# A message-passing GNN kernel: adjacency and weights loaded turned, permutations as transposes, one-hop stacking, prep steps placed anew

## The diff under test

- The host hands adj over with rows and columns exchanged, and w1 and w2 turned; TensorE's transposes of the weights go.
- VectorE no longer counts degrees: one instruction writes the nonzero pattern `nzT`, and TensorE's key step counts over it and adds each node's own key as a column of PSUM.
- The products of x and adj with `perm`, and that of `hsum` with the identity, are marked `is_transpose`. The product for the index of the output rows uses bf16 halves.
- `ustack` is written straight from `parts` by one DMA for each block of 32 rows, six for each turn, each counted for the quad that first needs it; the two-step way over DRAM goes.
- A quad of layer 0 waits for those takes that it uses, not for all of its graph.
- SyncE evaluates the branch on the overflow flag before it waits for the last stores, not after.
- All tables that place prep, uv, message and norm steps have new numbers.

```diff
-BLOCKS = [*range(0, NODES, 32), *range(16, NODES - 16, 32)]
-EVEN = NODES // 32
+BLOCKS = [0, 16, 32, 48, 80, 96]
 BLOCK_OF = [next(n for n, r in enumerate(BLOCKS) if r <= lo and hi <= r + 32) for lo, hi in WINDOWS]
+BLOCK_QUAD = [min(t // 4 for t in range(TILES) if BLOCK_OF[t] == n) for n in range(len(BLOCKS))]
+QUAD_BLOCKS = [16 * BLOCK_QUAD.count(q) for q in range(QUADS)]
...
-UV_AT = [-6, -2, 1, 3, 6, 9, 11, 15, 17, 20, 24, 26, 29, 33, 34, 39]
-REST_AT = [-6, -2, 1, 3, 6, 9, 11, 15, 17, 20, 24, 26, 29, 33, 36, 39]
-MID_AT = [-5, -1, 1, 3, 6, 9, 14, 16, 17, 21, 24, 26, 29, 33, 36, 39]
-LO_AT = [-5, -1, 1, 3, 6, 9, 14, 16, 17, 21, 24, 26, 29, 33, 36, 39]
-MSG_AT = [5, 9, 13, 15, 17, 20, 23, 26, 29, 32, 35, 38, 41, 44, 47]
-DONE_AT = [5, 9, 13, 15, 17, 20, 23, 26, 29, 32, 35, 38, 41, 44, 47]
-HSUM_AT = [6, 9, 14, 15, 17, 22, 23, 27, 30, 33, 36, 39, 42, 44]
+UV_AT = [-6, -4, 1, 2, 6, 8, 12, 15, 16, 20, 23, 26, 29, 31, 34, 39]
+REST_AT = [-6, -4, 1, 2, 6, 8, 12, 15, 17, 20, 24, 25, 29, 31, 36, 39]
+MID_AT = [-3, -1, 1, 3, 6, 8, 14, 17, 19, 22, 25, 26, 30, 32, 36, 39]
+LO_AT = [-7, -3, 2, 2, 6, 8, 14, 15, 16, 22, 23, 25, 30, 30, 38, 38]
+MSG_AT = [5, 9, 12, 15, 18, 20, 23, 26, 29, 33, 35, 38, 42, 44, 47]
...
 GROUP_OF = [c for c, graphs in enumerate(GROUPS) for g in graphs]
 TAKES = [(0, 3), (3, 6), (6, 11)]
+ENDS = [sum(r * c for r, c in REGIONS[:n]) for n in range(len(REGIONS) + 1)]
+QUAD_TAKES = [[i for i, (a, b) in enumerate(TAKES) if ENDS[a] < 512 * q + 512 and ENDS[b] > 512 * q] for q in range(QUADS)]
 PLACE = dict(
-    dve_deg=[-16, -13, 3, 27], pe_key=[-16, -14, 7, 31], dve_place=[-14, -13, 7, 31],
-    pe_xT=[-15, -9, 10, 37], act_xT=[-15, 0, 10, 38],
-    pe_adj1=[-15, -9, 9, 36], act_adj1=[-15, -7, 8, 33],
-    pe_adj2=[-14, -1, 12, 37], act_adj2=[-12, -2, 11, 37], pool_adj=[-2, 6, 12, 44],
-    dve_nz=[-12, -8, 12, 37], pe_rank=[-10, 2, 13, 41], dve_rank=[-12, -3, 14, 42],
-    pe_rowsum=[6, 12, 27, 50], act_rowsum=[6, 11, 28, 50], pool_base=[6, 19, 29, 52],
-    pe_index=[33, 42, 53, 63], dve_index=[34, 41, 51, 63],
-    dve_take0=[-11, -2, 3, 14, 18, 18, 48, 58],
-    dve_take1=[-11, -10, 5, 6, 19, 34, 42, 60],
-    dve_take2=[-11, -9, 11, 12, 25, 31, 49, 59],
-    pe_value=[4, 10, 16, 24, 36, 46, 58, 69],
-    dve_W=[1, 8, 17, 21, 34, 46, 58, 69],
+    dve_nzT=[-14, -13, 2, 24],
+    pe_key=[-16, -9, 7, 28],
+    dve_place=[-14, -12, 7, 27],
+    pe_xT=[-16, -6, 11, 38],
+    act_xT=[-13, 1, 9, 35],
+    pe_adj1=[-16, -2, 9, 31],
+    act_adj1=[-14, -7, 8, 32],
+    pe_adj2=[-15, -2, 10, 37],
+    act_adj2=[-13, -6, 11, 37],
+    pool_adj=[-3, 0, 14, 42],
+    dve_nz=[-13, -5, 12, 38],
+    pe_rank=[-9, 1, 14, 42],
+    dve_rank=[-11, -3, 13, 40],
+    pe_rowsum=[5, 14, 26, 48],
+    act_rowsum=[5, 13, 26, 49],
+    pool_base=[8, 22, 29, 49],
+    pe_index=[33, 42, 51, 64],
+    dve_index=[31, 41, 52, 67],
+    dve_take0=[-10, -4, -3, 13, 17, 18, 46, 61],
+    dve_take1=[-9, -9, 4, 5, 18, 32, 42, 60],
+    dve_take2=[-8, -10, 11, 11, 22, 31, 49, 60],
+    pe_value=[4, 7, 16, 19, 34, 43, 56, 70],
+    dve_W=[3, 7, 16, 21, 31, 41, 58, 70],
 )
-W1_AT, W2_AT = -15, -2
 WARM_FIRST = 30
 WARM_AT = {-16: 12, -14: 4, -13: 4}
 NORMS = [(0, 1), (2, 3), (4, 5), (6,), (7,)]
 NORM_AT = dict(
-    dve_stats=[50, 72, 88, 95, 100], act_root=[51, 75, 92, 96, 99], dve_rstd=[52, 80, 88, 99, 104],
-    dve_out=[56, 84, 94, 102, 104], pool_store=[60, 87, 95, 99, 99])
+    dve_stats=[45, 71, 89, 94, 101],
+    act_root=[52, 78, 92, 99, 104],
+    dve_rstd=[53, 83, 89, 102, 106],
+    dve_out=[55, 84, 98, 102, 107],
+    pool_store=[60, 90, 96, 99, 100],
...
                     sp.wait_ge(z_done, QUADS * (TURN[TURNS[k][0] - HOLD, TURNS[k][1]] + 1))
-                sp.dma_start(bounce[s].rearrange("(i p) d -> i p d", p=3), parts[:, s, :, 0:D]).then_inc(spilled[s], 16)
-                sp.wait_ge(spilled[s], 16 * (use + (s >= UNSTACKED)))
-                odd = bounce[s][3 * 16:3 * (NODES - 16), :]
-                sp.dma_start(ustack[0:96, s, 0:EVEN, :], bounce[s].rearrange("(b k) d -> k b d", k=96)).then_inc(stacked[s], 16)
-                sp.dma_start(ustack[0:96, s, EVEN:, :], odd.rearrange("(b k) d -> k b d", k=96)).then_inc(stacked[s], 16)
+                for n, r in enumerate(BLOCKS):
+                    sp.dma_start(ustack[0:96, s, n, :], parts[r:r + 32, s, :, 0:D]).then_inc(stacked[s][BLOCK_QUAD[n]], 16)
...
             with sp.If(overflow(sp) > 0):
+                sp.wait_ge(stored, 16 * GRAPHS)
                 for b in range(GRAPHS):
                     general(b)
                 sp.wait_ge(g_stored, 16 * GRAPHS)
...
-                pe.wait_ge(diag_ok, all_of.stop)
+                pe.wait_ge(nzT_ok, c + 1)
                 claim("PA", ("key", c))
-                mm(PA[:, 0:columns], onesb, degdiag[:, all_of, :], start=True, stop=False)
+                mm(PA[:, 0:columns], onesb, nzT[:, all_of, :], start=True, stop=False)
                 ties = tiediag.rearrange("p (a i) -> p a i", a=1).broadcast_to((128, len(GROUPS[c]), 128))
-                mm(PA[:, 0:columns], onesb, ties, start=False, stop=True).then_inc(written["PA"], 1)
+                mm(PA[:, 0:columns], onesb, ties, start=False, stop=True)
+                for i, g in enumerate(GROUPS[c]):
+                    own = PA[:, columns + i:columns + i + 1]
+                    mm(own, nzT[:, g, :], onesb[:, 0:1], start=False, stop=False, skip_group_check=True)
+                    last = mm(own, tiediag, onesb[:, 0:1], start=False, stop=True, skip_group_check=True)
+                last.then_inc(written["PA"], 1)
...
-                    last = mm(PB[:, 128 * i:128 * i + 128], adj_in[:, g, :], perm[:, g, :], start=True, stop=True)
+                    last = mm(PB[:, 128 * i:128 * i + 128], adj_in[:, g, :], perm[:, g, :], start=True, stop=True, is_transpose=True)
...
-                    last = mm(PB[:, 128 * i:128 * i + 128], perm[:, g, :], adj1[:, g, :], start=True, stop=True)
+                    last = mm(PB[:, 128 * i:128 * i + 128], adj1[:, g, :], perm[:, g, :], start=True, stop=True, is_transpose=True)
...
-                    if k >= UNSTACKED:
-                        pe.wait_ge(stacked[s], 32 * (g // HOLD + (s >= UNSTACKED)))
-                    if l == 0:
-                        pe.wait_ge(take_ok, len(TAKES) * (g + 1))
+                if l == 0:
+                    pe.wait_ge(take_ok, take_count(g, QUAD_TAKES[q]))
                 if k:
                     pe.wait_ge(m_ok[q], k)
                     if q < SPLIT_QUADS:
                         pe.wait_ge(mrest_ok[q], k)
...
-                    mm(PM[:, 0:128], hsum[:, g, :], ident, start=True, stop=False)
+                    mm(PM[:, 0:128], hsum[:, g, :], ident, start=True, stop=False, is_transpose=True)
...
-            def deg_step(c):
+            def nzT_step(c):
                 all_of, _ = span(c)
                 dve.wait_ge(adj_loaded[load_of[all_of.stop - 1]], 16)
-                for g in GROUPS[c]:
-                    last = V.tensor_scalar(junk[:, 0, g, :], adj_in[:, g, :], 0.0, None, ALU.not_equal, ALU.add,
-                                           accum_out=deg[:, g:g + 1])
-                last.then_inc(deg_ok, 1)
-                dve.wait_ge(deg_ok, c + 1)
-                if c == 0:
-                    dve.wait_ge(bits_in, 16)
-                for g in GROUPS[c]:
-                    V.tensor_scalar(degdiag[:, g, :], identb, deg[:, g:g + 1], None, ALU.mult).then_inc(diag_ok, 1)
+                V.tensor_scalar(nzT[:, all_of, :], adj_in[:, all_of, :], 0.0, None, ALU.not_equal).then_inc(nzT_ok, 1)
+            def place_step(c):
+                dve.wait_ge(written["PA"], number("PA", ("key", c)))
                 if c == 0:
                     dve.wait_ge(order_in, 16)
-                V.tensor_scalar(key[:, all_of], deg[:, all_of], tie, None, ALU.add).then_inc(key_ok, 1)
-            def place_step(c):
-                dve.wait_ge(written["PA"], number("PA", ("key", c)))
-                dve.wait_ge(key_ok, c + 1)
+                _, columns = span(c)

...
                 for i, g in enumerate(GROUPS[c]):
-                    last = V.tensor_scalar(junk[:, 1, g, :], PA[:, 128 * i:128 * i + 128], key[:, g:g + 1], None,
-                                           ALU.is_gt, ALU.add, accum_out=place[:, g:g + 1])
+                    last = V.tensor_scalar(junk[:, 1, g, :], PA[:, 128 * i:128 * i + 128], PA[:, columns + i:columns + i + 1],
+                                           None, ALU.is_gt, ALU.add, accum_out=place[:, g:g + 1])
...
-    for name, a in [(n, inputs[n]) for n in _INS] + [('tables_f32', cf), ('tables_bf16', cb)]:
+    w1 = _np.asarray(inputs['L0_gnn_w1']).reshape(LAYERS, D, 2, D).transpose(3, 0, 2, 1).reshape(D, LAYERS, 2 * D)
+    w2 = _np.asarray(inputs['L0_gnn_w2']).transpose(2, 0, 1)
+    turned = [('adj_turned', _np.asarray(inputs['adj']).swapaxes(1, 2)), ('w1_turned', w1), ('w2_turned', w2)]
```

(82 more changed lines are left out.)

3 lines of the change are left out of this document (removed).

## What the kernel has to compute

```python
def layer(h, adj, w1, b1, w2, b2):              # h: 64 graphs x 128 nodes x 128, adj: 64 x 128 x 128, about 6% nonzero
    ai = einsum('bnd,od->bno', h, w1[:, :128])
    aj = einsum('bnd,od->bno', h, w1[:, 128:])
    m = relu(ai[:, :, None, :] + aj[:, None, :, :] + b1)
    m = einsum('bijd,od->bijo', m, w2) + b2
    return h + (m * adj[..., None]).sum(axis=2)
h = layer(layer(x, adj, ...0), adj, ...1)        # two layers, float32
out = layernorm(x + h)
```

## Baseline

| | before |
|---|---|
| median of 3 runs | 130.64 us |
| the profiled execution, its time | 130.63 us |
| span of its slowest core (core 3) | 128.8 us |
| mean granted TensorE clock, core 3 | 0.938 |
| TensorE matmul busy | 106.4 us (83%) |
| VectorE busy | 91.6 us (71%) |
| GpSimd busy | 69.5 us (54%) |
| ScalarE busy | 48.9 us (38%) |
| TensorE busy in 28 to 110 us | 75.6 of 82 us |
| `ustack<-bounce`, from issue to landing | 2.1 and 2.7 us |

### Profiler output for the unedited kernel

One profiled execution on the slowest core, in us unless ns is written; L12 is line 12 of the kernel. 1 busy time (PEld: TensorE's weight loads), 2 busy tenths in 40 slices (PEclk: granted clock), 3 DMA queues, 4 the chain that ended last, 5 costly groups with the idle time before them and its releaser, 6 DMA issues.

```text
span 128.8 us, 4083 instructions; the slowest of 8 cores (125.6 to 128.8 us)
## 1 busy us (share of the span) xinstructions
PE 106.4 (83%) x1593; PEld 99.2 (77%) x1593; DVE 91.6 (71%) x317; ACT 48.9 (38%) x116; POOL 69.5 (54%) x90
## 2 busy tenths in 40 slices
PE   6579879937999989988969997997999999996200
PEld 6477679936998979967959996978899999886100
DVE  1366999994699999895472788799448577659700
ACT  3024344613265444424522464424344554433000
POOL 0049525951367585845534852964973864682620
PEclk9968999998699999999996899999999999999965
DMA  5797360112201222120132121230403132210110
GB/s 70 177 216 221 147 170 1 34 35 51 53 5 31 59 45 47 30 54 12 29 84 58 31 59 31 53 68 21 119 11 72 33 71 47 45 41 5 45 45 5
DMA packets 20157, 7.82 MB, mean 61 GB/s; under 512 B 16546, under 2 KB 19494, under 8 KB 20134
## 3 DMA queue, kind: packets, MB, share of 16 engines
q1 hardware_dynamic: 19878, 6.99, 23.2%
q0 software_dynamic: 256, 0.52, 1.1%
HBM read 5.57 MB, written 1.90 MB: 58 GB/s over the span
## 4 chain that ended last, share of the span: by engine, by line
PE 39%; DVE 32%; issue 9%; POOL 6%; ACT 4%; DMA 3%; POOLq 1%; SPq 1%; DVEq 0%; ACTq 0%
PE Z L573 12%; DVE take L917 12%; PE PS L549 4%; DVE mrest L946 4%; POOL out_dram L829 4%; PE PS L535 4%; PE Z L578 4%; DMA CF<-in_tables_f_dram 3%; DVE perm L887 3%; ACT m L690 3%; POOL mlo L800 2%; DVE uvrest L938 2%; PE PM L591 2%; PE PU L517 2%; DVE junk L882 2%
## 5 line engine op out<-in xcount | busy, mean ns | idle before, releaser
L573 PE MATMUL Z<-parts,take 128*128 128x128 bf16 x528 | 50.7, 222 | 2.4 <-issue 1.5
L800 POOL TENSOR_TENSOR mlo<-mrest 128x512 bf16<-128x512 f32 x31 | 32.7, 1055 | 32.4 <-DVE mrest L946 32.2
L573 PEld LDWEIGHTS Z<-parts,take 128*128 128x128 bf16 x528 | 40.0, 104 | 3.2 <-issue 2.9
L690 ACT ACTIVATE m<-Z 128x512 f32<-128x512 f32 (+1 forms) x48 | 26.7, 560 | 30.8 <-PE Z L578 28.1
L578 PE MATMUL Z<-ustack,CB 99*128 99x128 bf16 x154 | 34.4, 223 | 0.0
L946 DVE SCALAR_TENSOR_TENSOR mrest<-Z,m 128x512 f32<-128x512 f32 x32 | 21.9, 683 | 7.1 <-ACT m L690 7.0
L917 DVE TENSOR_TENSOR take<-rank,CB 128x112 bf16<-128x112 bf16 (+9 forms) x88 | 23.5, 330 | 0.0
L535 PE MATMUL PS<-W,m 128*128 128x32 f32 (+1 forms) x96 | 17.2, 262 | 1.3 <-DVE W L931 1.3
L535 PEld LDWEIGHTS PS<-W,m 128*128 128x128 f32 x96 | 15.2, 197 | 2.5 <-DVE W L931 1.9
L549 PE MATMUL PS<-Wparts,mlo 128*128 128x96 bf16 (+3 forms) x128 | 16.0, 191 | 0.0
L549 PE MATMUL PS<-Wparts,mrest 128*128 128x96 bf16 (+3 forms) x128 | 15.7, 191 | 0.0
(11 more groups left out here) (96 smaller groups left out, 177.1 us busy)
## 6 DMA issues: line engine op xcount, KB each, us to landing
bounce<-parts SPq DMA_DIRECT2D x14, 96.0 KB, 2.1
ustack<-bounce SPq DMA_DIRECT2D x14, 96.0 KB, 2.1
CB<-in_tables_bf_dram SPq DMA_DIRECT2D x3, 352.0 KB, 6.1
ustack<-bounce SPq DMA_DIRECT2D x14, 72.0 KB, 2.7
CF<-in_tables_f_dram SPq DMA_DIRECT2D x1, 289.0 KB, 5.7
adj_in<-in_adj_dram SPq DMA_DIRECT2D x2, 128.0 KB, 3.3
x_in<-in_x_dram SPq DMA_DIRECT2D x2, 128.0 KB, 5.1
w_in<-in_L_gnn_w_dram SPq DMA_DIRECT2D x1, 256.0 KB, 4.5
```

Source lines behind the costliest of these rows:

```text
L573: mm(o, take[:, g, 128 * t:128 * t + 128], parts[:, s, p, D:2 * D], start=(p == 0), stop=False)
L690: nc.scalar.activation(m[:, k % 2, tiles, :], Z[q][:, 0:tiles.stop - tiles.start, :], ACT.Relu).then_inc(m_ok[q], 1)
L800: P.tensor_tensor(mlo[:, k % 2, tiles, :], rest, top(rest), ALU.subtract).then_inc(mlo_ok[q], 1)
```

## On the chip

The edit saved 6.3% of the run time.

The kernel after takes 120.97 us (median of 4 executions, 120.62 to 121.98), the kernel before 130.12 us (median of 4, 129.48 to 131.68) on the same chip, 9.15 us less. So compared, the kernel before takes 129.59 us and the gain is 8.6 us; the ratio is put at 0.937, with the 95% interval 0.933 to 0.942, or 7.5 to 8.7 us.

A forecast was written before the change was run, and what follows sets the result against it. TensorE was taken to bound the middle (106.4 of 128.8 us busy), VectorE the start, a serial tail the end; 2.5, 2.5, 0.5 and 1 us sum to 6.5 of 130.6, forecast 124.2 us, range 120.5 to 128.0.

The forecast's parts named there:

- the start: Between first perm and first adj2: halved products, w1 transposes gone, lighter count, fewer takes awaited; about 3 us, 2.5 counted.
- the middle: Where TensorE is the limit: about 3.5 us less TensorE work and lighter VectorE, counted as 2.5 us; the stacking 0.5 us.
- the end: Serial tail: SyncE reads the overflow flag and branches before the last store lands, estimated 1 us.
- a hop less: Stacking in the middle: SyncE waited 24.0 us on the hop, TensorE hardly; removing it only frees the placing, 0.5 us.
- the degrees: VectorE in the middle: loses 8 x (281 + 412) ns, 5.5 us, and gets about 2 back for nzT.
- The strongest case against the forecast: Newly placed takes or stack issues precede what TensorE needs; savings become idle time: 131 us or more; no separate chance given.
- The transposes' worth: Products for x, adj and hsum: marking as transposes halves records; 0.6 + 0.4 us at the start, the rest in the middle.

## Review

### Why the prediction was right in the time and wrong in its terms

The forecast was 124.2 us, with 120.5 to 128.0; 120.97 lies just inside. It summed 2.5 us from the start, 2.5 and 0.5 from the middle, and 1 from the end (130.64 less these 6.5 us is 124.1). The direction held, and no term did as it was put. By the medians of the eight cores the start came out 4.6 us worse than forecast, the loop 6.1 us better and the end 1.2 us better. That their sum stayed within the range is luck.

**The main cause.** The loop, from the first Z product to the last product, went from 100.7 to 91.6 us (medians of the eight cores), -9.1 us, as much as the whole span lost (-9.2). Neither the new steps nor the new places bring that by themselves. With the places of before and everything else new the kernel took 125.9 us, and its loop 98.1 us in cores where it is 100.4 before and 92.4 after; with the new places alone in the kernel before it took 143.6 us, 14.0 us slower, its first Z product 6.9 us and its loop 3.3 us of that. The two together take 120.97 us. What ties them most tightly is the stacking of U by direct transfers: alone it changed nothing (129.9 us, ratio 1.0008), but with it put back to two hops the finished kernel took 129.8 us, as much as the kernel before on that chip, and TensorE waited 8.2 us for stacks in the core looked at. By way of DRAM 6.1 us pass from the last part of U to the product that needs it. In the four turns where the finished kernel then waited it has 2.6 to 4.9 us for this; the kernel before has 5.1 to 8.9 us in the same turns. The forecast said that a hop less "only frees the placing: 0.5 us". Freeing the placing was right; the step that failed is pricing it at what TensorE waited in the old order, near zero, instead of at what the new order would wait without it. The new places and the direct stacking were not run together without the other new steps, so how much those are needed stays open.

**The middle: right about the work, wrong about the idle time.** The forecast gave 3.5 us less TensorE work after the start and counted 2.5 of it; busy time in the loop fell by 3.9 us (92.3 to 88.4). But idle time in the loop fell too, from 8.6 to 3.2 us, and the forecast had no term for it. With the old places the idle time stays in spite of all new steps (8.1 us in cores 4 to 7, where it is 8.2 before and 3.7 after). On VectorE the degrees gave back what was forecast, 5.5 us, for nzT instructions of 0.29 us for each of four groups, 1.2 us where 2 were allowed; with the degrees counted by VectorE again the kernel took 123.6 us, 2.7 more. The strongest case against the forecast had been that steps placed anew run into what TensorE needs and turn savings into idle time. In the loop with the new steps they did not; with the old steps the same tables made the kernel 14.0 us slower.

**A term that was missing: the takes.** The same 88 instructions cost VectorE 23.8 us before and 17.9 after. With the new tables in the old kernel they cost 17.5 us, with the old tables in the new one 24.6 to 26.5 us: it is the placing and not the other steps. The trace of the kernel before shows what happens to single ones. Takes of VectorE, timeline (start us, us, engine, line, what):

```profile
35.63 0.66 DVE L917 TENSOR_TENSOR take<-rank,CB 128x176 bf16<-128x176 bf16 x1
...
87.78 0.23 DVE L917 TENSOR_TENSOR take<-rank,CB 128x176 bf16<-128x176 bf16 x1
```

GpSimd in the same trace, timeline, around either of them:

```profile
35.46 1.45 POOL L808 TENSOR_TENSOR adjw<-adjw 128x256 f32<-128x256 f32 x2 [0.99 <-ACT adjw L676]
```

```profile
85.68 1.04 POOL L800 TENSOR_TENSOR mlo<-mrest 128x512 bf16<-128x512 f32 x1 [0.78 <-DVE mrest L946]
88.39 0.72 POOL L794 TENSOR_TENSOR parts<-uvrest,parts 128x256 bf16<-128x256 f32 x1 [1.67 <-ACT parts L676]
```

The same form takes 0.66 us while GpSimd works and 0.23 us while it rests. In the slowest core of the kernel before, 66 of the 88 takes took 0.17 to 0.25 us. The other 22 took 0.44 to 1.07 us; each of them began while GpSimd ran a tensor instruction, and 20 of them ended 0.04 to 0.11 us after that instruction did. In the slowest core of the kernel after 12 takes are long instead of 22. The Trainium skill, "SBUF — State Buffer", section "SBUF: two separate sides", says that VectorE and GpSimd share a pair of ports as an exclusive lock, held for a whole instruction, also for a VectorE instruction with two SBUF inputs against one of GpSimd that reads SBUF. By that rule, the trace agrees: a take has two SBUF inputs, and its longest, 1.07 us, is about one `mlo` of GpSimd (1.04). Placing only the takes as before cost 2.9 us of time, so this is a good half of what the old places cost. Placing only the steps of U and V as before lengthened the loop by as much (2.9 us, the takes at 22.6 us though their own places had not changed), and gave 1.8 us of it back in the start.

**The start: the wrong sign.** Forecast: 2.5 us earlier, from halved products, no transposes of w1 and takes waited for by quad. The halving is in the trace (1.22 to 0.69 us, 0.85 to 0.43), and with the old places the first Z product does start 1.3 us earlier than before (15.8 against 17.1 us in cores 4 to 7). In the kernel after it starts at 19.1 us. The step that failed is taking VectorE's takes for what ends last before the first Z product in the new order too. In the kernel before that holds: in seven of the eight cores the product starts 0.14 to 0.15 us after the eleventh take. In the kernel after the eleven takes are done 1.8 to 3.7 us ahead, and in all eight cores the product starts 0.10 us after GpSimd ends the last part of the first U and V. ScalarE and GpSimd in core 4 of the kernel after, timeline:

```profile
17.82 0.38 ACT L671 ACTIVATE adjw<-PB 128x256 f32<-128x256 f32 x1 [0.78 <-PE PB L464]
18.10 0.71 ACT L671 ACTIVATE parts<-uvrest 128x256 bf16<-128x256 f32 x2
```

```profile
18.65 1.38 POOL L786 TENSOR_TENSOR parts<-uvrest,parts 128x256 bf16<-128x256 f32 x2 [4.94 <-ACT parts L671]
```

The new tables place ScalarE's part of that split (unit -3, before -5) behind its copy of the second group's last product for adj. That product is late: TensorE takes the second U and V ahead of that group's products for x and adj and waits 2.0 us there for VectorE. It is busy in 4.1 of the 8 us from 12 to 20 us, its granted clock falls to 0.50 (1.2 GHz), and the first products of the loop run at that level until 24 us. The slowest core of the kernel before held 1.00 from 12 to 28 us. The low clock is part of the delay: from the second U and V to that group's last product for adj core 4 takes 4.1 us and starts Z at 19.5, while core 1, whose clock was 0.91 from 12 to 16 us where core 4 had 0.69, takes 2.6 us and starts it at 17.0. How much is the order's and how much the clock's was not taken apart. So the places that gain in the loop cost 3.3 us here (15.8 to 19.1). The larger part is in the steps of U and V: with those put back Z starts at 17.3 us, and behind the takes again.

**The transposes' worth: right by size, elsewhere than thought.** The forecast took a product marked as a transpose for half of a full float32 one, nearly all of it gained after the start. Made full products again, they cost 3.9 us, the 3.5 to 4.5 that 32 records at 0.11 to 0.14 us come to. The loop grew by 0.8 us only; in two cores the start ran on at the low clock and Z started at 22 us. How much of the 3.9 us is work and how much clock was not taken apart.

**The end: the mechanism right, the size too small.** Forecast: 1 us for reading the overflow flag and branching before the last stores land. From the start of the last store to the end it was 6.4 us and is 2.8; with the branch alone put back behind the stores it was 5.9 to 6.1 us, and the time 124.8 us, 3.9 more. The term was worth more than three times its estimate. From the last product to the start of the last store the kernel after takes 1.4 us more: under the new norm tables graphs 4 and 5 are written late, and four stores queue on GpSimd at 1.27 us each.

Put back one by one in the kernel after, the terms cost 3.9 (branch), 3.9 (transposes), 2.7 (degrees on VectorE), 4.9 (places) and 8.9 us (hops): 24.3 us for a change of 8.6. They are not shares of a sum. That each one's price is that of disturbing an order fitted to all the others is the reading that fits; it was not shown for each.

### What to carry to other kernels

Where each engine runs a fixed program, a step that frees latency off the path shows nothing until the order is fitted to it, and an order fitted to new steps can be ruinous for the old ones: measure both together, and price a hop by what the tighter order would wait. Look at the spread of one instruction's duration at equal shape; where it reaches that of another engine's instruction, its place is worth as much as its work. Anything at the very end that depends on nothing late, such as a flag and a branch, goes ahead of the last wait.

### What the runs showed of the hardware that was not expected

- SyncE's read of the overflow flag and the branch over the general path, put behind the last wait, lengthened the end of the program from 2.8 to 5.9 us after the start of the last store.
- A bf16 comparison of 52 to 192 elements on VectorE took 0.17 to 0.25 us beside an idle GpSimd. Begun while GpSimd ran a tensor instruction it took up to 1.07 us, and 20 of the 22 long ones ended 0.04 to 0.11 us after that instruction.
- Cores of one execution and one program part in the start: with full products two cores had a granted clock of 0.50 to 0.52 from 16 to 24 us and five had 1.00, and the first Z products of the eight lie up to 4.6 us apart (17.5 to 22.1).
- A direct transfer of 24 KB from 32 partitions with three parts each to 96 partitions landed in 1.9 us, against 3.4 + 2.1 us and a new issue for the way over DRAM in the piece shown.
